# Positive parts of the keys formed by ScalarE in PSUM instead of by VectorE on the way to the sum

## The chip, the cores and the metric

The kernel runs as one program on the 8 NeuronCores of a Trainium2 chip (cores 0 to 3 are one die, 4 to 7 the other). Each core computes the same code on its own rotation of the input. The metric is the device time of the slowest core, in microseconds, for one execution; lower is better.

## What is computed

Two transformer blocks with modulated layer norms. The part that matters here is the first block's attention, four layers deep, on 4096 tokens of width 256. For each layer i, cut to what the change touches:

```python
q = x @ Wq[i] + bq[i]
k = x @ Wk[i] + bk[i]
v = x @ Wv[i] + bv[i]
Q = elu(q) + 1.0
K = elu(k) + 1.0
KV = einsum('nsh,nsh->nh', K, v)      # sum over the tokens
Ksum = sum(K, axis=1)                 # sum over the tokens
V = Q * KV / (Q * Ksum + 1e-06)
a = gelu(gelu(V @ Wo[i] + bo[i]))
x = ln(a + x)
x = ln(gelu(gelu(x @ W1[i] + b1[i]) @ W2[i] + b2[i]) + x)
```

`elu(k) + 1` is `max(k, 0) + exp(min(k, 0))`, where k already holds its bias. After the four layers come a mixture of experts, a gated linear attention and a second mixture of experts. They are untouched.

## The kernel before

Data lies with its channels on partitions: 256 channels are two chunks (KC = 2) of 128 partitions, tokens run along the free dimension. Each core goes over all 4096 tokens in every layer, in nine units of work (u = 0 to 8): two of 256 tokens, then seven of 512. The last layer has units of 320, 512, six of 512 and 192 tokens. 36 units of 2 chunks make 72 executions of each line below that works by chunk.

Products are made in three passes: each operand is split into a high part and a rest (`x_h`, `x_l`, `whi`, `wlo`), and `products` (L121, L122, L126) issues six matmuls per chunk of output. A unit's products are its keys, its values and, for units 0 to 5 (0 and 1 in the last layer), its queries: 36 matmuls with queries, 24 without. The queries of units 6 to 8 come after unit 8, in the layer's `prologue`. This stage, from unit 0 to unit 8, is called the projection below; behind it each layer has its output projection and its feed-forward part ("turns").

PSUM has eight banks of 512 fp32 columns per partition. A product takes a pair of them (two chunks). In the projection three pairs (banks 4, 0 and 2) go round in the order of the products: with queries the keys always have pair 4, the values pair 0, the queries pair 2. `before_in_banks` makes TensorE wait, ahead of a product, for whoever reads the previous content of that pair: `kk_s` for keys (after L935), `kv_done` for values (after L941), `q_read` for queries (after L635). So the keys of unit u+1 wait for `kk_s` of unit u. Where a unit has no queries the pairs shift, and it is the values of unit u that wait for the keys of unit u-1.

Everything is ordered by queues written out by hand, one per engine, each executed in order, with semaphores between them:

- TensorE, per unit: keys, values, queries. The first chunk of the keys waits between its fourth and fifth matmul for `xa_l_s`, the low part of the unit's input.
- ScalarE, per unit: two Relus of the negated product into the buffer `neg` (L622, one for each chunk), one Exp over both chunks (L628), one weight rounding (`whi`, L654) for units 0 to 7; then, for units with queries, two negative parts (L622), Exp (L628) and two positive parts into `pos` (L635). In layers 1 to 3 a few operations of the layer before are put in between (L604, L611).
- VectorE, per unit: `key_value` (L931 twice, L935 twice, L941 twice), then for units with queries `query` (L949, L956), then `high` of unit u+2 (L910), which rounds the next input. At the end of the projection L979 adds up the sums; `value` (L990, L996, L998) begins with it.
- GpSimd, per unit: the low part of the input (L538), which follows L910, and one low part of weights (L528), which follows L654.

In `key_value` L931 adds the bias to the exponential (SBUF to SBUF), and L935 takes the larger of the product in PSUM and minus the bias and adds the first result to it, with a running sum: `max(z, -b) + (e + b)` is `max(z + b, 0) + e`. L941 multiplies the outcome by the values.

Of the kernel before, what the change touches and what calls it, by code (L numbers as in the profile page):

```python
# [24 lines left out]
ALU = mybir.AluOpType  # L25
ACT = mybir.ActivationFunctionType
# [6 lines left out]
KC = D // P  # L33
# [63 lines left out]
def named(sem, prefix, names):  # L97
    return {n: sem(prefix + n) for n in names.split()}
# [7 lines left out]
def wait(eng, sem, count):  # L106

    if count > 0:
        eng.wait_ge(sem, count)
# [255 lines left out]

def layers(nc, m, io):


    ctx = ExitStack()
    with ctx:  # L370
        sem = semaphores(nc, ctx)
# [3 lines left out]
        acc = sb("acc", [P, 4, NL])  # L375
        tot = sb("tot", [P, 4])
        warm = sb("warm", [P, 1])
        nprm = sb("nprm", [P, LAYERS * LCOLS])
        Q = m.wide
        xcur, ps, ident, stage_a = m.xcur, m.ps, m.ident, m.stage_a  # L380
# [3 lines left out]
        with nc.sbuf_tensor("V", [P, KC, T], F32) as V:  # L384
# [14 lines left out]

        stage_b_in = [sem("stage_b_in%d" % i) for i in range(SLOTS)]  # L400
        s = named(sem, "", "high_s low_s next_hi stage_a_free nprm_s "
                  "xa_h_s xa_l_s k_mm v_mm q_mm neg_k neg_q elu_k elu_q q_read plus_s minus_s kk_s kv_done q_done tot_s warm_s "
                  "den_s rec_s v_s v_h_s v_l_s wo_mm g1_s g2_s y1_s tr_a st_a ag_a var_a rs_a nm_a back_a evac_a x_l_s "
                  "w1_mm h_s h_l_s w2_mm f2_s y2_s tr_b st_b ag_b var_b rs_b nm_b back_b evac_b")
        block = ctx.enter_context(nc.Block())
# [5 lines left out]
        def units(L):  # L411

            return TILES if L < LAYERS - 1 else LAST_UNITS
# [5 lines left out]
        def fill(L):  # L419
            return range(6, NL) if L < LAYERS - 1 else range(0)  # L420

        def g_of(L, t):
            return NL * L + t
# [15 lines left out]
        def bank_of(L, kind, u):  # L439

            if kind == "q" and u in fill(L):
                return (6, 0, 6)[u - fill(L).start]
            return (4, 0, 2)[PRODUCTS[L].index((kind, u)) % 3]
# [15 lines left out]
        def neg_of(L, kind, u):  # L459

            n = ELUS.index((kind, g_of(L, u)))
            earlier_one = None
            if n >= R_NEG:
                of, g = ELUS[n - R_NEG]
                earlier_one = (s["kv_done"], g + 1) if of == "k" else (s["q_done"], g + 1)
            return neg[:, n % R_NEG], earlier_one

        def turns_before(L, u):

            a, w = units(L)[u]  # L470
            return max(i for i, (b, _) in enumerate(TILES) if b < a + w) + 1
# [12 lines left out]
        def vec(L, name, c, table=None):  # L484
            a = L * LCOLS + LAYER_COLS[name] + c
            return (m.prm if table is None else table)[:, a:a + 1]
# [106 lines left out]
        def _(act):  # L593
# [20 lines left out]
            def negatives(L, kind, u):  # L614
                w, g, bank = units(L)[u][1], g_of(L, u), bank_of(L, kind, u)
                out, free = neg_of(L, kind, u)
                bias, mm, done = ("bk", s["k_mm"], s["neg_k"]) if kind == "k" else ("bq", s["q_mm"], s["neg_q"])
                if free:
                    act.wait_ge(*free)
                for c in range(KC):  # L620
                    act.wait_ge(mm, KC * g + c + 1)
                    act.activation(out[:, c, 0:w], ps[:, bank + c, 0:w], ACT.Relu, bias=vec(L, bias, c, nprm), scale=-1.0).then_inc(done, 1)  # L622

            def exponentials(L, kind, u):
                w, g = units(L)[u][1], g_of(L, u)
                out, _ = neg_of(L, kind, u)
                act.wait_ge(s["neg_" + kind], KC * (g + 1))
                act.activation(out[:, :, 0:w], out[:, :, 0:w], ACT.Exp, scale=-1.0).then_inc(s["elu_" + kind], 1)  # L628

            def positives(L, u):  # L630
                w, g, bank = units(L)[u][1], g_of(L, u), bank_of(L, "q", u)

                wait(act, s["q_done"], g)
                for c in range(KC):
                    act.activation(pos[:, c, 0:w], ps[:, bank + c, 0:w], ACT.Relu, bias=vec(L, "bq", c)).then_inc(s["q_read"], 1)  # L635

            def keys(L, u):
                negatives(L, "k", u)
                exponentials(L, "k", u)

            def queries(L, u):
                negatives(L, "q", u)
                exponentials(L, "q", u)
                positives(L, u)
# [44 lines left out]
            def prologue(L):  # L689
                late = fill(L)  # L690
                if late:
                    queries(L, late[0])
                v_high(L, 0, 0)
                if late:
                    negatives(L, "q", late[1])
                    exponentials(L, "q", late[1])
                v_high(L, 0, 1)
                gelu_table()
                gelus_a(L, 0)
                if late:  # L700
                    positives(L, late[1])
                    negatives(L, "q", late[2])
                    exponentials(L, "q", late[2])
                evac_norm_a(L, 0)
                gelu_table()
# [190 lines left out]
        def _(dve):  # L896
            def high(L, u):
                (a, w), (hi, _) = units(L)[u], slot(u)
                if u == 6:
                    wait(dve, s["w2_mm"], FC * g_of(L, 0))  # L900
                elif u >= 2:

                    dve.wait_ge(*products_of_unit(L, {7: 3, 8: 4}.get(u, u - 2)))
                elif L:

                    dve.wait_ge(s["w1_mm"], FC * (g_of(L, 0) - 1 + u))
                if L:

                    dve.wait_ge(s["evac_b"], g_of(L - 1, 0) + turns_before(L, u))
                dve.tensor_copy(hi[:, :, 0:w], xcur[:, :, a:a + w]).then_inc(s["xa_h_s"], 1)  # L910
# [15 lines left out]
            def key_value(L, u):  # L926
                g, w = g_of(L, u), units(L)[u][1]
                e, _ = neg_of(L, "k", u)
                dve.wait_ge(s["elu_k"], g + 1)
                for c in range(KC):  # L930
                    k = dve.tensor_scalar(e[:, c, 0:w], e[:, c, 0:w], vec(L, "bk", c), None, ALU.add)  # L931
                k.then_inc(s["plus_s"], 1)
                dve.wait_ge(s["plus_s"], g + 1)
                for c in range(KC):
                    k = dve.scalar_tensor_tensor(out=e[:, c, 0:w], in0=ps[:, bank_of(L, "k", u) + c, 0:w], scalar=vec(L, "bk", c, nprm), in1=e[:, c, 0:w],  # L935
                                                 op0=ALU.max, op1=ALU.add, accum_out=acc[:, c, u:u + 1])
                k.then_inc(s["kk_s"], 1)
                dve.wait_ge(s["kk_s"], g + 1)
                dve.wait_ge(s["v_mm"], g + 1)
                for c in range(KC):  # L940
                    k = dve.scalar_tensor_tensor(out=e[:, c, 0:w], in0=ps[:, bank_of(L, "v", u) + c, 0:w], scalar=vec(L, "bv", c), in1=e[:, c, 0:w],  # L941
                                                 op0=ALU.add, op1=ALU.mult, accum_out=acc[:, KC + c, u:u + 1])
                k.then_inc(s["kv_done"], 1)
# [1138 lines left out]
def build_program():  # L2082
    nc = bass.Bass("TRN2", target_bir_lowering=False)
    io = {name: nc.dram_tensor("in_" + name, shape, F32, kind="ExternalInput").ap() for name, shape in INPUTS.items()}
    out = nc.dram_tensor("out_y", (KC, P, T), F32, kind="ExternalOutput").ap()
    gate_rows = nc.dram_tensor("gate_rows", (E0, WIN), F32, kind="Internal").ap()
    with ExitStack() as ctx:
        m = shared(nc, ctx)
        setup(nc, m, io)
        layers(nc, m, io)  # L2090
        with ExitStack() as gla:

            m.state_in = gla.enter_context(nc.sbuf_tensor("state_in", [P, KC, P], F32))
            m.gla_h, m.gla_l = (gla.enter_context(nc.sbuf_tensor(n, [P, 4 * KC * D], F32R)) for n in ("gla_h", "gla_l"))
            experts(nc, m, io, gate_rows)

            m.wf_h = gla.enter_context(nc.sbuf_tensor("wf_h", [P, WF_PIECES * WF_PIECE], F32R))
            gated_attention(nc, m, io)
            routed_ffn(nc, m, io, out)
    return nc  # L2100
# [61 lines left out]
```

## Time and profile before

| | |
|---|---|
| time, median of 3 runs | 1705.52 us (1703.39 to 1781.42) |
| the profiled execution's own time | 1704.0 us |
| its span on the slowest core (core 3) | 1702.5 us |
| spans of the eight cores | 1696.5 to 1702.5 us |
| granted TensorE clock, mean by core | 0.897 to 0.910 of full |
| busy on the slowest core | TensorE 82%, VectorE 59%, ScalarE 52%, GpSimd 41% |

The span runs from the first to the last instruction of a core; the execution's own time lies 1.5 us above it. Busy shares are averages over stages with different limits, so they say little about one stage. The run of 1781.42 us is a disturbed one.

### The profile page before, as it was taken

What the parts mean: (1) busy time and instruction counts of PE and PEld (TensorE: products, weight loads), DVE (VectorE), ACT (ScalarE), POOL (GpSimd) and SP (SyncE); (2) the same over time, 40 slices, a digit from 0 to 9 for tenths busy, and PEclk for the clock granted to TensorE, in tenths of its full rate; (3) what the DMA queues carried; (4) which work ended last, traced back from release to release, by engine and by line L of the source; (5) the groups of instructions that cost most, each with busy time, mean ns of one, the idle gap of its engine ahead of it and who ended that gap; (6) DMA issues with size and microseconds to landing.
All of it is one profiled execution on the core that took longest, in us unless ns stands there. A gap on an engine that the chain in (4) does not pass through costs nothing. (4 is left out here: it accounts for less than half of the span.)

```text
span 1702.5 us, 22272 instructions; the slowest of 8 cores (1696.5 to 1702.5 us)
## 1 busy us (share of the span) xinstructions
PE 1399.6 (82%) x6702; PEld 1143.9 (67%) x6702; DVE 1004.4 (59%) x1801; ACT 885.8 (52%) x1423; POOL 697.1 (41%) x527
## 2 busy tenths in 40 slices
PE   7887599998885799998876799989757699865496
PEld 7766577777765677777656677768555588754274
DVE  6577576662677466653885567645952476746221
ACT  2556365655656366656664465566343576634211
POOL 2432245445433255454423455545423484315111
PEclk9988699999897699999997899999978799987598
DMA  6110000000110000000100000000030244021000
GB/s 194 50 49 8 1 1 1 1 1 0 44 31 1 1 1 1 1 1 7 46 24 1 1 1 1 1 1 13 13 122 1 66 140 113 37 88 40 1 0 13
DMA packets 15803, 47.49 MB, mean 28 GB/s; under 512 B 1204, under 2 KB 6716, under 8 KB 12872
## 3 DMA queue, kind: packets, MB, share of 16 engines
q1 hardware_dynamic: 15688, 46.07, 8.9%
q8 instruction: 58, 0.95, 0.2%
q14 instruction: 57, 0.47, 0.1%
HBM read 45.52 MB, written 0.55 MB: 27 GB/s over the span
## 5 line engine op out<-in xcount | busy, mean ns | idle before, releaser
L121 PE MATMUL ps<-x_h,whi 128*128 128x512 f32 (+2 forms) x824 | 327.8, 401 | 58.2 <-DVE neg L935 30.6
L570 POOL TENSOR_TENSOR h_l<-hf,h_h 128x512 fp32r<-128x512 f32 (+2 forms) x232 | 276.5, 1197 | 225.9 <-ACT h_h L719 225.9
L716 ACT ACTIVATE hf<-ps,prm 128x512 f32<-128x512 f32 (+2 forms) x232 | 149.1, 643 | 325.5 <-PE ps L126 207.0
L122 PE MATMUL ps<-x_h,wlo 128*128 128x512 f32 (+2 forms) x824 | 314.5, 385 | 0.0
L126 PE MATMUL ps<-x_l,whi 128*128 128x512 f32 (+2 forms) x824 | 250.9, 388 | 8.3 <-POOL x_l L538 4.2
L121 PEld LDWEIGHTS ps<-x_h,whi 128*128 128x128 f32 x824 | 168.3, 204 | 100.4 <-issue 75.6
L126 PEld LDWEIGHTS ps<-x_l,whi 128*128 128x128 f32 x824 | 157.2, 204 | 46.8 <-issue 21.0
L122 PEld LDWEIGHTS ps<-x_h,wlo 128*128 128x128 f32 x824 | 169.2, 205 | 23.7
L861 PE MATMUL ps<-h_h,whi 128*128 128x512 f32 (+2 forms) x464 | 174.4, 379 | 0.0
L862 PE MATMUL ps<-h_h,wlo 128*128 128x512 f32 (+2 forms) x464 | 173.2, 377 | 0.0
L865 PE MATMUL ps<-h_l,whi 128*128 128x512 f32 (+2 forms) x464 | 137.7, 379 | 30.0 <-POOL h_l L570 30.0
L996 DVE RECIPROCAL V<-V 128x512 f32<-128x512 f32 (+2 forms) x50 | 155.6, 3112 | 4.9
L719 ACT ACTIVATE h_h<-ps,prm 128x512 fp32r<-128x512 f32 (+2 forms) x232 | 148.3, 639 | 0.0
L622 ACT ACTIVATE neg<-ps,nprm 128x512 f32<-128x512 f32 (+3 forms) x130 | 81.1, 640 | 122.2 <-PE ps L126 122.0
L865 PEld LDWEIGHTS ps<-h_l,whi 128*128 128x128 f32 x464 | 84.8, 196 | 51.8 <-issue 36.9
L548 POOL TENSOR_TENSOR v_l<-V,v_h 128x512 fp32r<-128x512 f32 (+2 forms) x50 | 60.0, 1200 | 138.0 <-ACT v_h L665 138.0
L538 POOL TENSOR_TENSOR x_l<-xcur,x_h 128x1024 fp32r<-128x1024 f32 (+3 forms) x32 | 67.9, 2127 | 109.8 <-DVE x_h L910 109.8
L861 PEld LDWEIGHTS ps<-h_h,whi 128*128 128x128 f32 x464 | 92.2, 199 | 15.8
L862 PEld LDWEIGHTS ps<-h_h,wlo 128*128 128x128 f32 x464 | 91.6, 197 | 15.7
L931 DVE TENSOR_SCALAR neg<-neg,prm 128x512 f32<-128x512 f32 (+3 forms) x72 | 79.0, 1139 | 38.9 <-ACT neg L628 38.9
L221 POOL TENSOR_TENSOR rstd_b<-veps_b,minus_half 128x4 f32<-128x4 f32 (+2 forms) x36 | 48.3, 1342 | 128.3 <-DVE veps_b L209 100.6
L915 DVE TENSOR_TENSOR f<-f,x 128x1024 f32<-128x1024 f32 (+2 forms) x29 | 42.5, 1464 | 73.0 <-ACT f L604 73.0
(324 smaller groups left out, 2841.1 us busy)
## 6 DMA issues: line engine op xcount, KB each, us to landing
xcur<-in_wmoe SPq DMA_DIRECT2D x9, 1024.0 KB, 5.3
stage_b<-in_wl SPq DMA_DIRECT2D x16, 320.0 KB, 2.9
wide<-in_wmoe SPq DMA_DIRECT2D x5, 1024.0 KB, 5.4
xt<-in_x SPq DMA_DIRECT2D x8, 512.0 KB, 6.5
stage_b<-in_wl SPq DMA_DIRECT2D x16, 256.0 KB, 2.6
xcur<-in_wf SPq DMA_DIRECT2D x4, 1024.0 KB, 11.3
wide<-in_wmod SPq DMA_DIRECT2D x2, 1536.0 KB, 12.9
stage_a<-in_wl SPq DMA_DIRECT2D x4, 768.0 KB, 6.2
```

Source lines behind the costliest of these rows:

```text
L121: pe.matmul(out, wh, mh, start=start and i == 0, stop=False)
L122: pe.matmul(out, wl, mh, start=False, stop=False)
L126: mm = pe.matmul(out, wh, ml, start=False, stop=stop and i == k - 1)
L570: pool.tensor_tensor(h_l[:, n % R_HH, 0:w], hf[:, n % R_HF, 0:w], h_h[:, n % R_HH, 0:w].bitcast(F32), ALU.subtract).then_inc(s["h_l_s"], 1)
L622: act.activation(out[:, c, 0:w], ps[:, bank + c, 0:w], ACT.Relu, bias=vec(L, bias, c, nprm), scale=-1.0).then_inc(done, 1)
L716: act.activation(hf[:, n % R_HF, 0:w], ps[:, n % R_BANK, 0:w], ACT.Gelu_apprx_tanh, bias=vec(L, "b1", n))
L719: act.activation(h_h[:, n % R_HH, 0:w], ps[:, n % R_BANK, 0:w], ACT.Gelu_apprx_tanh, bias=vec(L, "b1", n)).then_inc(s["h_s"], 1)
L861: pe.matmul(ps[:, 2 + c, 0:w], wh, h_h[:, n % R_HH, 0:w], start=n == 0, stop=False)
L862: pe.matmul(ps[:, 2 + c, 0:w], wl, h_h[:, n % R_HH, 0:w], start=False, stop=False)
L865: mm = pe.matmul(ps[:, 2 + c, 0:w], weight(whi, W_2, n, D, c), h_l[:, n % R_HH, 0:w], start=False, stop=n == FC - 1)
L931: k = dve.tensor_scalar(e[:, c, 0:w], e[:, c, 0:w], vec(L, "bk", c), None, ALU.add)
L996: dve.reciprocal(out, out).then_inc(s["rec_s"], 1)
```

## The change

ScalarE, after the two negative parts of a unit's keys, applies Relu with the bias to the same product and writes the result over it in PSUM (`key_positives`, two instructions per unit). They are put ahead of the Exp. Each waits for the negative part of its chunk. VectorE no longer adds the bias to the exponential; it waits for both the Exp and the positive parts, and adds the exponential to what stands in PSUM, with the running sum as before. Queries, values and all else stay.

```diff
+            def key_positives(L, u):
+
+                w, g, bank = units(L)[u][1], g_of(L, u), bank_of(L, "k", u)
+                for c in range(KC):
+                    act.wait_ge(s["neg_k"], KC * g + c + 1)
+                    act.activation(ps[:, bank + c, 0:w], ps[:, bank + c, 0:w], ACT.Relu, bias=vec(L, "bk", c)).then_inc(s["pos_k"], 1)
+
@@
             def keys(L, u):
                 negatives(L, "k", u)
+                key_positives(L, u)
                 exponentials(L, "k", u)
@@ key_value
                 dve.wait_ge(s["elu_k"], g + 1)
+                dve.wait_ge(s["pos_k"], KC * (g + 1))
                 for c in range(KC):
-                    k = dve.tensor_scalar(e[:, c, 0:w], e[:, c, 0:w], vec(L, "bk", c), None, ALU.add)
-                k.then_inc(s["plus_s"], 1)
-                dve.wait_ge(s["plus_s"], g + 1)
-                for c in range(KC):
-                    k = dve.scalar_tensor_tensor(out=e[:, c, 0:w], in0=ps[:, bank_of(L, "k", u) + c, 0:w], scalar=vec(L, "bk", c, nprm), in1=e[:, c, 0:w],
-                                                 op0=ALU.max, op1=ALU.add, accum_out=acc[:, c, u:u + 1])
+                    k = dve.scalar_tensor_tensor(out=e[:, c, 0:w], in0=ps[:, bank_of(L, "k", u) + c, 0:w], scalar=1.0, in1=e[:, c, 0:w],
+                                                 op0=ALU.mult, op1=ALU.add, accum_out=acc[:, c, u:u + 1])
                 k.then_inc(s["kk_s"], 1)
```

## Rows read from the trace of the kernel before

**Rows 1.** The page, part 1: busy time, share and instructions of each engine.

```profile
PE 1399.6 (82%) x6702; PEld 1143.9 (67%) x6702; DVE 1004.4 (59%) x1801; ACT 885.8 (52%) x1423; POOL 697.1 (41%) x527
```

**Rows 2.** Waits, whole span: who waited for whom; us in total, times, longest.

```profile
PE ps L121 <- DVE neg L935: 37.4, 21, 4.6
```

**Rows 3.** Timeline of PE: start, us, engine, line, operation; idle time before, releaser.

```profile
66.92 0.77 PE L121 MATMUL ps<-x_h,whi 128*128 128x512 f32 x1 [4.61 <-DVE neg L935]
...
77.26 0.39 PE L121 MATMUL ps<-x_h,whi 128*128 128x512 f32 x1
...
78.66 0.40 PE L121 MATMUL ps<-x_h,whi 128*128 128x512 f32 x1
...
88.76 0.77 PE L121 MATMUL ps<-x_h,whi 128*128 128x512 f32 x1 [2.97 <-DVE neg L935]
...
438.68 0.47 PE L121 MATMUL ps<-x_h,whi 128*128 128x512 f32 x1 [2.80 <-DVE neg L935]
...
812.83 0.47 PE L121 MATMUL ps<-x_h,whi 128*128 128x512 f32 x1 [2.46 <-DVE neg L935]
...
823.61 0.47 PE L121 MATMUL ps<-x_h,whi 128*128 128x512 f32 x1 [1.31 <-DVE neg L935]
```

**Rows 4.** One line's instructions over the span: durations in ns, min/median/max.

```profile
L935 DVE SCALAR_TENSOR_TENSOR neg<-ps,nprm,neg x72: 414/747/752, 55.8 to 1232.7; 128x512 f32<-128x512 f32 x56, 128x256 f32<-128x256 f32 x12, 128x320 f32<-128x320 f32 x2, 128x192 f32<-128x192 f32 x2
```

**Rows 5.** Timeline of ACT, layer 0, end of unit 2 and keys of unit 3.

```profile
77.52 0.69 ACT L622 ACTIVATE neg<-ps,nprm 128x512 f32<-128x512 f32 x1 [0.71 <-PE ps L126]
78.30 1.06 ACT L628 ACTIVATE neg<-neg 128x1024 f32<-128x1024 f32 x1
79.27 1.25 ACT L635 ACTIVATE pos<-ps,prm 128x512 f32<-128x512 f32 x2
80.41 1.27 ACT L622 ACTIVATE neg<-ps,nprm 128x512 f32<-128x512 f32 x2
81.77 1.06 ACT L628 ACTIVATE neg<-neg 128x1024 f32<-128x1024 f32 x1
82.73 0.72 ACT L654 ACTIVATE whi<-stage_b 128x640 fp32r<-128x640 f32 x1
```

**Rows 6.** Timeline of POOL and DVE in the same stretch.

```profile
82.60 2.41 POOL L538 TENSOR_TENSOR x_l<-xcur,x_h 128x1024 fp32r<-128x1024 f32 x1 [6.40 <-DVE x_h L910]
...
84.95 1.73 POOL L528 TENSOR_TENSOR wlo<-stage_b,whi 128x640 fp32r<-128x640 f32 x1
...
82.94 4.04 DVE L931 TENSOR_SCALAR neg<-neg,prm 128x512 f32<-128x512 f32 x2 [0.48 <-ACT neg L628]
87.08 0.75 DVE L935 SCALAR_TENSOR_TENSOR neg<-ps,nprm,neg 128x512 f32<-128x512 f32 x1
```

**Rows 7.** Timeline of DVE and POOL elsewhere in layer 0.

```profile
96.27 0.88 DVE L931 TENSOR_SCALAR neg<-neg,prm 128x512 f32<-128x512 f32 x2 [3.54 <-ACT neg L628]
...
118.45 1.48 POOL L528 TENSOR_TENSOR wlo<-stage_b,whi 128x512 fp32r<-128x512 f32 x1 [0.67 <-ACT whi L654]
...
118.88 0.75 DVE L935 SCALAR_TENSOR_TENSOR neg<-ps,nprm,neg 128x512 f32<-128x512 f32 x1
```

**Rows 8.** Waits of PE in the last layer's projection (1187 to 1232 us).

```profile
PE ps L121 <- DVE neg L935: 4.3, 4, 1.4
PE ps L126 <- POOL x_l L538: 2.7, 4, 0.9
PE ps L126 <- POOL h_l L538: 1.2, 1, 1.2
```

**Rows 9.** Timeline of DVE: L979, the end of the four projections.

```profile
133.97 0.19 DVE L979 TENSOR_REDUCE tot<-acc 128x4 f32<-128x36 f32 x1
...
506.23 0.19 DVE L979 TENSOR_REDUCE tot<-acc 128x4 f32<-128x36 f32 x1
...
876.97 0.19 DVE L979 TENSOR_REDUCE tot<-acc 128x4 f32<-128x36 f32 x1
...
1234.18 0.19 DVE L979 TENSOR_REDUCE tot<-acc 128x4 f32<-128x36 f32 x1
```

More of the change, by code:

```diff
@@ L401, in layers @@
         s = named(sem, "", "high_s low_s next_hi stage_a_free nprm_s "
-                  "xa_h_s xa_l_s k_mm v_mm q_mm neg_k neg_q elu_k elu_q q_read plus_s minus_s kk_s kv_done q_done tot_s warm_s "
+                  "xa_h_s xa_l_s k_mm v_mm q_mm neg_k neg_q pos_k elu_k elu_q q_read minus_s kk_s kv_done q_done tot_s warm_s "
                   "den_s rec_s v_s v_h_s v_l_s wo_mm g1_s g2_s y1_s tr_a st_a ag_a var_a rs_a nm_a back_a evac_a x_l_s "
```

## The prediction, as it was made before the changed kernel had run

> **What bounds the kernel now.** I read the page first. TensorE is busy 82% of the span, and no other engine comes near it [rows 1]; so the other engines matter only where they make TensorE wait. The chain that ended last follows just the final 4% of the span here, and says nothing about the projections. The view that does is the list of waits: TensorE sat idle 37.4 us, 21 times, until L935 had read the keys [rows 2]. The timeline of TensorE shows where: once per unit or once in two units of every projection, at the keys of the next unit, because that product goes into the banks that L935 reads [rows 3]. The idle time isn't the whole loss. Six matmuls normally take 78.66 - 77.26 = 1.40 us, so one takes 0.23 us; behind the waits of 4.61 and 2.97 us the matmul row is twice as long (0.77 against 0.39 us), which is TensorE at 1.2 GHz instead of 2.4 [rows 3].
>
> Then I asked why L935 is late. In unit 3 of layer 0 the two L931 take 4.04 us together; elsewhere the same pair takes 0.88 us [rows 6, 7]. The slow pair starts at 82.94, after L538 on GpSimd (82.60 to 85.01) and ends at 86.98, just after L528 (84.95 to 86.68) [rows 6]. So each L931 ends when one GpSimd operation ends: VectorE's SBUF-to-SBUF operation waits for it. L935 doesn't: at 118.88 it lies inside an L528 and takes its usual 0.75 us [rows 7], and over all 72 its longest is 752 ns [rows 4]. The Trainium skill (GPSIMD Engine Reference, Specifications) says that GpSimd shares its SBUF interfaces with VectorE, with contention for instructions in a two-port mode or with two SBUF inputs. By that rule L931 is exposed and L935, with one input in PSUM, is not; the trace agrees.
>
> **The change, part by part.** I walk one unit of 512 tokens with queries. T is the end of its queries on TensorE; the rows give T = 77.26 for unit 2, where the next unit's keys begin [rows 3].
>
> Before: the second negative part starts at T + 0.26, the Exp at T + 1.04, the positive parts at T + 2.01, the keys' negative parts at T + 3.15, their Exp at T + 4.51, its end at T + 5.57 [rows 5]. L931 begins 0.11 later and takes 4.04; L935 begins at T + 9.82, takes two starts of 0.67 and 0.75 us (it would end at T + 11.24) and TensorE resumes 0.26 later, at T + 11.50 = 88.76 [rows 3, 6]. The work of TensorE is 6 x 1.395 = 8.37 us for a unit. The difference is the wait of 2.97 us.
>
> Removed: 72 L931. Where GpSimd runs, a pair costs 4.04 + 0.10 us on this chain; where it doesn't, 0.88 + 0.10 [rows 6, 7].
>
> Added: 72 Relus on ScalarE, PSUM to PSUM, which the trace doesn't have. The nearest row is L635: the same Relu of the same banks, written to SBUF, two starts in 1.14 us, 0.57 each [rows 5]. I take 0.57. Against the gap of 1.36 us between the keys' first negative part and the Exp (0.57 + 0.69 + 0.10 of handing over), the new order has four starts of 0.57 and no gap, since the Exp's wait is over by then: 2.32 us, or +0.96. From above: if two of them don't overlap each costs 0.69 + 0.09 = 0.78 (a full L622, and the step from its end to L628 [rows 5]), +1.4 in all. From below, half of the Exp's 0.97 us for twice the columns, 0.48; that would bring the keys forward by 0.2 us, where TensorE isn't ready for them. The Trainium skill (ScalarE: Activation LUTs, Step-by-step: what each stage is for) calls PSUM the lower-latency destination for ScalarE. By it my lower bound would be the right one and the sum would stay, to within 1 us; no row before shows such a write.
>
> The new walk: the Exp of the keys ends at T + 5.57 + 0.96 = T + 6.53, L935 runs from T + 6.64 to T + 8.06, `kk_s` gives a start at T + 8.32 to 8.42 with the second wait on VectorE. TensorE wants T + 8.37. So the wait of 2.97 us goes to about 0.05. The slack is nil: whatever is added to ScalarE's chain above this comes back in full.
>
> What is late next? ScalarE's own load per unit is 7.5 us (neg 1.2, pos 1.14, Exp 0.97, weights 0.63, neg 1.36, Exp 0.97, pos 1.14, as distances between starts [rows 5]), under 8.37. The low input of unit u+2 is ready at T + 7.75 (85.01), needed after four matmuls of the keys at T + 9.3 [rows 6]. L941 ends near T + 9.8, its banks are wanted at T + 11.2. None binds. Where a unit has no queries two things do. Unit 7's keys are wanted at T5 + 5.63, T5 being the end of unit 5's queries, but its low input comes at T5 + 7.95; so they end at T5 + 9.8 and unit 8's at T5 + 15.5. From there the Exp ends after 0.26 + 0.57 + 1.14 + 1.06 = 3.0, L935 and L941 take 0.11 + 1.42 + 0.25 + 1.42, and L979 starts at T5 + 22.0.
>
> Now the sum, layer by layer, against the starts of L979 [rows 9].
> - Layer 0: unit 2's keys, which start at 66.92, follow 256-column keys of unit 1 whose pair of L931 took 4 us too; without it, and with 0.75 more on ScalarE, they start at 63.4. T2 = 71.8, T5 = 71.8 + 3 x 8.42 = 97.1, L979 at 119.1 instead of 133.97: 14.9 us. TensorE still idles some 1.1 us before unit 2; if its clock falls behind that, 1.7 to 2.5 us of it are lost. I keep 12.5.
> - Layer 1: unit 2 waits for VectorE, which is busy with the statistics of the layer before, so only 0.5 us go there: 438.68 becomes 438.2 [rows 3]. T2 = 438.2 + 8.37 + 0.8 (transposes of the last tile) + 1.7 (clock; an estimate from layer 0: some eight matmuls at 0.43 instead of 0.23 us, since the wait ahead stays over 2 us) = 449.1, T5 = 474.4, L979 at 496.4 instead of 506.23: 9.8 us.
> - Layer 2: 812.83 becomes 812.4 [rows 3]; T2 = 821.6, T5 = 846.8, L979 at 868.8 instead of 876.97: 8.2 us. The clock is full there already: the row behind the wait of 1.31 us at 823.61 has 0.47, not 0.77 [rows 3].
> - Layer 3: units 2 to 8 have no queries. The waits are 4.3 + 2.7 + 1.2 = 8.2 us [rows 8]. Left over: unit u+2's low input comes 9.8 us after the end of unit u's keys and 1.86 us before the end of its own, so two units take 11.7 instead of 11.16, some 0.3 us per unit or 1.5 in five. VectorE is 2 us behind at the end, because two pairs of L931 stand in a row there; that goes. 8.7 us.
>
> Together 12.5 + 9.8 + 8.2 + 8.7 = 39.2 us. Nothing behind the four L979 changes: their work begins with L979 and neither the queries nor the turns are touched. The profiled execution took 1704.0 us, 1.5 below the median of the runs shown; 1704.0 - 39 = **1665 us**, 2.3% less. A change of 2%, 34 us here, is about what a measurement of this kernel can tell from none.
>
> **The rivals.**
> - *Most of it, but ScalarE binds.* At 0.78 us for each new Relu, the start of the next keys moves from T + 8.42 to T + 8.8. Some 12 units of the layers 0 to 2 pay 0.4 us each, the ends of the four projections as much again: 39 - 7 = 32 us, 1672. A second handover (Exp waits, VectorE's two waits) at 0.1 per unit adds 3. For: the slack is nil. Against: L635 overlaps its neighbour. 1670 to 1677.
> - *The contention moves.* L949, L956 and L910 go from SBUF to SBUF as well. If the earlier `kk_s` shifts L949 into an L538 or L528, it takes up to 2.4 us more, L910 and L538 follow, and the low input comes at T + 10.35 instead of 7.95, 1 us too late. In 14 units that is 14 us: 1679. Against: in the walk L538 and L528 fill T + 5.3 to T + 9.4, which is T' + 1.0 for the next unit, and L949 starts at T' + 2.1. By the skill's rule above L956, with two SBUF inputs, is exposed too; at T + 3.4 to T + 4.6 it is 0.7 us clear.
> - *More than forecast.* The clock keeps full in layers 0 and 1 (+4 to 5 us), unit 7's low input comes earlier (+1.5 us in each of three layers): 1655.
> - *Slower.* The new Relus are far dearer than any row suggests, say because a read and a write of one bank don't overlap. Place: ScalarE between keys' negative parts and Exp. With p for one, the keys start at T + 8.42 + 2 (p - 0.57). Two units took 88.76 - 66.92 = 21.84 us before, 10.9 each [rows 3], so from p = 1.8 us on the kernel is slower; at p = 2.4, 1.2 us in each of 27 units gives 1704 + 32 = 1736.
> - *It doesn't do what it says.* If L935 with a multiply instead of a maximum were slower than 0.75, or took over L931's waiting for GpSimd, the 4 us would stay and ScalarE's 0.96 come on top: 36 x 0.96 = 35 us, 1739. Against: [rows 4], and its operands lie as before. It counts with the slower case.
>
> **How the numbers follow.** Forecast (1655 to 1670) 0.55, ScalarE binds (1670 to 1677) 0.18, contention moves or something else keeps half (1677 to 1690) 0.13, more than forecast (below 1655) 0.09, slower than before or no gain 0.05. The bound for "faster by over 2%" is 1671; it takes the forecast, the better case and a small part of the second: 0.66. Within 2%: 0.30. Slower by over 2%: 0.04. The range leaves out the tails on both sides: 1652 to 1684.
>
> **What would show it.** No L931; 72 ScalarE rows `ps<-ps` of about 0.69 us, 0.57 from start to start. L935 still at 0.75, at L949 no rows over 1.3 us. The wait of TensorE for L935 falls from 37.4 us to below 12, with the 2 to 2.5 us ahead of unit 2 in layers 1 and 2 still there. L979 at about 121, 484, 846 and 1195. A new wait of TensorE for L538 at unit 7, some 1.4 us. It is wrong if the new rows last over 0.8 us, if L538 makes TensorE wait in most units, or if the clock falls in places where it was full.

## The result, and the profile after

| | before | after |
|---|---|---|
| ratio of the times, 95% interval | 1 | 0.9727 [0.9708, 0.9746] |
| the profiled execution's own time | 1704.0 us | 1659.8 us |
| its span, slowest core | 1702.5 us (core 3) | 1658.3 us (core 7) |
| TensorE waits for the keys' reader | 37.4 us, 21 times | 7.8 us, 7 times |

The kernel is 2.7% faster. Of the changed kernel's four own executions two fell in the chip's disturbed state (1734 and 1738 us), which is why their plain median, 1697 us, isn't used; run again for the experiments it had a median of 1660.2 us and a ratio of 0.9731 [0.9716, 0.9745].

The page of the changed kernel, part 1, answers to [rows 1]. VectorE lost 81 us of busy time, ScalarE gained 32, and TensorE has 14 us less at the same count of matmuls, which goes with the clock below.

```profile
PE 1385.5 (84%) x6702; PEld 1138.0 (69%) x6702; DVE 923.0 (56%) x1729; ACT 917.7 (55%) x1495; POOL 692.8 (42%) x527
```

Its list of waits, against [rows 2]:

```profile
PE ps L121 <- DVE neg L939: 7.8, 7, 2.0
```

The best single view of what happened is the busy time over the four projections, each from the first matmul of unit 0's keys to the start of L979 (L983 after). Columns: stretch, its length, busy time of PE, PEld, DVE, ACT and POOL, the granted clock, DMA share, GB/s. First the kernel before:

```profile
49.50:133.97 84.47, 72.38 (x300) 59.13 (x301) 56.99 (x111) 44.80 (x67) 31.83 (x18) 0.90 0.18 54
425.10:506.20 81.10, 70.30 (x317) 56.99 (x316) 58.72 (x123) 47.51 (x71) 31.46 (x18) 0.92 0.13 40
799.60:877.00 77.40, 66.09 (x321) 53.25 (x320) 64.09 (x124) 48.41 (x72) 31.45 (x18) 1.00 0.14 42
1168.80:1234.20 65.40, 54.30 (x257) 42.85 (x255) 58.51 (x116) 34.38 (x50) 31.75 (x18) 1.00 0.06 17
sum 308.37, PE 263.06 PEld 212.22 DVE 238.31 ACT 175.09 POOL 126.49; mean PE 65.77 PEld 53.06 DVE 59.58 ACT 43.77 POOL 31.62
```

Then the changed one:

```profile
51.40:120.70 69.30, 66.26 (x304) 55.12 (x304) 38.19 (x93) 53.31 (x86) 30.91 (x18) 1.00 0.22 66
413.10:481.80 68.70, 64.69 (x320) 53.55 (x319) 41.87 (x105) 55.76 (x90) 30.30 (x18) 1.00 0.17 47
774.60:843.30 68.70, 64.66 (x321) 53.57 (x320) 41.91 (x106) 55.79 (x90) 30.31 (x18) 1.00 0.15 47
1136.00:1191.60 55.60, 52.86 (x257) 43.32 (x255) 35.47 (x98) 42.95 (x68) 30.46 (x18) 1.00 0.07 20
sum 262.30, PE 248.47 PEld 205.57 DVE 157.43 ACT 207.80 POOL 121.97; mean PE 62.12 PEld 51.39 DVE 39.36 ACT 51.95 POOL 30.49
```

The reader is to see three things.

First, the projections lost 308.4 - 262.3 = 46.1 us, and the whole execution 44.2: everything happened here. The 2 us between the two numbers aren't a loss elsewhere. The two profiles show different cores, 3 before and 7 after, each the slowest of its execution. As a mean of the eight cores, each with its own projections, these went from 306.0 to 261.7 us and the spans from 1699.9 to 1655.5: 44.3 of 44.4 us.

Second, the three like projections were 84, 81 and 77 us long and are 69 each.

Third, the clock column of layers 0 and 1 went from 0.90 and 0.92 to 1.00, where layers 2 and 3 had been all along. (In the changed kernel layer 0 reads 0.94 to 0.96 on cores 0, 3, 4 and 6. That lies ahead of unit 2: from 60 us on all eight cores read 1.00 in layers 0 and 1.) What the lower clock had cost can be read in layer 1 of the kernel before, because there the cores differ. The waits of TensorE for L935 are the same, 10.7 us on core 3 and on core 0. But cores 0 and 4 kept the full clock and took 78.1 us, and the five cores at 0.92 took 81.1 to 81.3. Core 0, same columns:

```profile
426.55:504.60 78.05, 66.26 (x321) 53.37 (x320) 64.66 (x124) 48.35 (x72) 31.43 (x18) 1.00 0.13 41
```

So some 3 of the 12.4 us that layer 1 gained are clock, and the rest is waiting. Neither the first matmul behind a wait nor the length of the wait tells whether the clock falls. At 438.68 the first one takes 0.47 us [rows 3], as at full clock, but from 1 us later until about 443 they take 0.63:

```profile
440.50 0.63 PE L121 MATMUL ps<-x_h,whi 128*128 128x512 f32 x1
```

Cores 0 and 4 kept the full clock behind the same wait of 2.8 us. Behind the wait of 2.97 us ahead of unit 4 of layer 0, where core 3 is at half [rows 3], cores 1, 2 and 5 kept it too. What decides between them no run here shows.

One unit of the changed kernel, against [rows 5, 6]; first ScalarE and VectorE in layer 0, with T = 73.88 the end of unit 2's queries:

```profile
74.92 1.06 ACT L627 ACTIVATE neg<-neg 128x1024 f32<-128x1024 f32 x1
75.89 1.25 ACT L641 ACTIVATE pos<-ps,prm 128x512 f32<-128x512 f32 x2
77.03 1.26 ACT L621 ACTIVATE neg<-ps,nprm 128x512 f32<-128x512 f32 x2
78.17 1.25 ACT L634 ACTIVATE ps<-ps,prm 128x512 f32<-128x512 f32 x2
79.31 1.09 ACT L627 ACTIVATE neg<-neg 128x1024 f32<-128x1024 f32 x1
...
80.58 0.69 DVE L939 SCALAR_TENSOR_TENSOR neg<-ps,neg 128x512 f32<-128x512 f32 x1 [1.50 <-ACT neg L627]
81.19 0.69 DVE L939 SCALAR_TENSOR_TENSOR neg<-ps,neg 128x512 f32<-128x512 f32 x1
```

and GpSimd, whose two operations fill the same stretch as before:

```profile
79.22 2.40 POOL L537 TENSOR_TENSOR x_l<-xcur,x_h 128x1024 fp32r<-128x1024 f32 x1 [5.52 <-DVE x_h L917]
81.58 1.58 POOL L527 TENSOR_TENSOR wlo<-stage_b,whi 128x640 fp32r<-128x640 f32 x1
```

The new Relus (L634) start 0.57 us apart; from the first negative part to the Exp it is 79.31 - 77.03 = 2.28 us, 2.32 were forecast. L939 begins at T + 6.70 (forecast T + 6.64) while L537 is running, and isn't held up. TensorE starts the keys of units 2, 3, 4 and 5 in an even beat of 8.4 us, against [rows 3]; what is left of its waits is mainly the one ahead of unit 2 (here, in layer 1 and in layer 2) and one for L537 in unit 7:

```profile
65.44 0.47 PE L121 MATMUL ps<-x_h,whi 128*128 128x512 f32 x1 [1.26 <-DVE neg L939]
...
73.88 0.40 PE L121 MATMUL ps<-x_h,whi 128*128 128x512 f32 x1
...
82.25 0.40 PE L121 MATMUL ps<-x_h,whi 128*128 128x512 f32 x1
...
90.65 0.39 PE L121 MATMUL ps<-x_h,whi 128*128 128x512 f32 x1
...
106.91 0.47 PE L126 MATMUL ps<-x_l,whi 128*128 128x512 f32 x1 [1.20 <-POOL x_l L537]
...
425.72 0.47 PE L121 MATMUL ps<-x_h,whi 128*128 128x512 f32 x1 [1.97 <-DVE neg L939]
```

The ends of the projections, which the forecast put at 121, 484, 846 and 1195, against [rows 9]:

```profile
120.68 0.19 DVE L983 TENSOR_REDUCE tot<-acc 128x4 f32<-128x36 f32 x1
...
481.80 0.19 DVE L983 TENSOR_REDUCE tot<-acc 128x4 f32<-128x36 f32 x1
...
843.28 0.19 DVE L983 TENSOR_REDUCE tot<-acc 128x4 f32<-128x36 f32 x1
...
1191.57 0.19 DVE L983 TENSOR_REDUCE tot<-acc 128x4 f32<-128x36 f32 x1
```

### The profile page after: what moved, and what is told of

It reads as the page before. It is cut to its first block and busy times, and to the rows that moved or that the text cites. A ratio compares the mean times of both kernels' runs of the same rounds, so it can differ in the third digit from the quotient of the medians.

```text
span 1658.3 us, 22344 instructions; the slowest of 8 cores (1653.3 to 1658.3 us)
## 1 busy us (share of the span) xinstructions
PE 1385.5 (84%) x6702; PEld 1138.0 (69%) x6702; DVE 923.0 (56%) x1729; ACT 917.7 (55%) x1495; POOL 692.8 (42%) x527
## 5 line engine op out<-in xcount | busy, mean ns | idle before, releaser
L121 PE MATMUL ps<-x_h,whi 128*128 128x512 f32 (+2 forms) x824 | 323.2, 395 | 35.8 <-ACT x L689 20.9
L537 POOL TENSOR_TENSOR x_l<-xcur,x_h 128x1024 fp32r<-128x1024 f32 (+3 forms) x32 | 67.7, 2120 | 78.9 <-DVE x_h L917 78.9
L221 POOL TENSOR_TENSOR rstd_a<-veps_a,minus_half 128x4 f32<-128x4 f32 (+2 forms) x37 | 36.8, 995 | 118.6 <-DVE veps_a L209 102.2
```

Of the source, the lines that this page charges most:

```text
L121: pe.matmul(out, wh, mh, start=start and i == 0, stop=False)
L221: return pool.tensor_tensor(rstd[:, 0:nb], veps[:, 0:nb], m.minus_half[:, 0:nb], ALU.pow)
```

## The experiments

The theory is that VectorE's SBUF-to-SBUF addition waits for GpSimd, that this wait and not the amount of VectorE's work held TensorE, and that ScalarE's new Relus just fit. "Projections" is the sum of the four stretches measured as above, from each kernel's own profile.

| run | time, median of all its runs | ratio, 95% interval | projections |
|---|---|---|---|
| before | 1705.1 to 1705.7 us | 1 | 308.4 us |
| changed, again | 1660.2 us | 0.9731 [0.9716, 0.9745] | 262.0 us |
| no bias addition, no new Relus | 1655.8 us | 0.9705 [0.9682, 0.9727] | 256.4 us |
| bias addition from PSUM instead | 1671.0 us | 0.9793 [0.9763, 0.9822] | 274.2 us |
| changed, SBUF operation kept | 1710.0 us | 1.0005 [0.9968, 1.0042] | 314.2 us |
| changed, Relu twice | 1676.6 us | 0.9822 [0.9793, 0.9852] | 275.6 us |
| changed, scalar from a tile | 1661.7 us | 0.9744 [0.9731, 0.9757] | 263.7 us |
| changed, input of unit 7 early | 1660.2 us | 0.9734 [0.9721, 0.9747] | 260.3 us |
| that, positives by chunk | 1659.9 us | 0.9740 [0.9727, 0.9752] | 259.6 us |

**The addition taken out, and nothing else.** From the kernel before:

```diff
-                for c in range(KC):
-                    k = dve.tensor_scalar(e[:, c, 0:w], e[:, c, 0:w], vec(L, "bk", c), None, ALU.add)
-                k.then_inc(s["plus_s"], 1)
-                dve.wait_ge(s["plus_s"], g + 1)
```

> The kernel before with only the 72 bias additions of L931 taken out and nothing given to ScalarE; the keys' sum leaves the bias of the keys out once. Theory (the 4 us pairs behind GpSimd were the whole delay, ScalarE's new Relus cost 0.96 us of a chain that then just fits): the keys' result comes at T + 7.1 instead of T + 8.1, TensorE doesn't wait for it either way, so only the four ends of the projections gain 1 us each and the last layer a little: 1653 to 1659 us, within 6 us of the changed kernel. Rival (the new Relus cost TensorE something in every unit): more than 10 us below the changed kernel, 1650 or less. Rival (the gain came from ScalarE's part, by the banks or the order): above 1680.

Measured 1655.8 us. The whole gain comes with the removal. The new Relus cost what lies between the two kernels, and that is not something in every unit: 4 us in the time, where the intervals of the two ratios overlap, and 5.6 us in the projections (262.0 against 256.4), 1.1 to 1.6 us in each.

**As many operations in the same place, but reading PSUM.** From the kernel before; the product counts for nothing (times 0.0) and the bias is left out:

```diff
-                    k = dve.tensor_scalar(e[:, c, 0:w], e[:, c, 0:w], vec(L, "bk", c), None, ALU.add)
+                    k = dve.scalar_tensor_tensor(out=e[:, c, 0:w], in0=ps[:, bank_of(L, "k", u) + c, 0:w], scalar=0.0, in1=e[:, c, 0:w],
+                                                 op0=ALU.mult, op1=ALU.add)
```

> The kernel before, with L931 replaced by a scalar_tensor_tensor that reads PSUM (times 0.0) and the exponential; the bias of the keys is left out of it. VectorE then does more work than before (0.69 instead of 0.44 us of each, +0.5 us per unit) but with no operation from SBUF to SBUF alone there. Theory (L931 waits for GpSimd): the pair takes 1.3 us wherever GpSimd is, the keys' result lets TensorE go on at T + 8.9 against 8.37 wanted: waits of 0.5 us in some 12 units, the ends 0.3 later each: 1664 to 1674 us. Rival (what pays is less work for VectorE): slower than before, 1706 to 1722.

Measured 1671.0 us. This is the sharpest of the runs: VectorE again has 72 operations where L931 stood, each of them longer than an undisturbed L931 (0.68 us against 0.44), and the kernel is 2% faster than before (ratio 0.9793). The line of the new operation over the span (durations in ns, min/median/max):

```profile
L931 DVE SCALAR_TENSOR_TENSOR neg<-ps,neg x72: 348/681/695, 55.9 to 1198.6; 128x512 f32<-128x512 f32 x56, 128x256 f32<-128x256 f32 x12, 128x320 f32<-128x320 f32 x2, 128x192 f32<-128x192 f32 x2
```

And one pair that lies inside L538, in the timeline:

```profile
78.14 2.41 POOL L538 TENSOR_TENSOR x_l<-xcur,x_h 128x1024 fp32r<-128x1024 f32 x1 [6.08 <-DVE x_h L910]
80.50 1.56 POOL L528 TENSOR_TENSOR wlo<-stage_b,whi 128x640 fp32r<-128x640 f32 x1
...
78.47 1.29 DVE L931 SCALAR_TENSOR_TENSOR neg<-ps,neg 128x512 f32<-128x512 f32 x2 [0.48 <-ACT neg L628]
```

None of the 72 takes over 0.70 us, where a pair from SBUF took 4.04 [rows 6].

This run changes two things at once, where the operand lies and the kind of operation (scalar_tensor_tensor for tensor_scalar). Rows of the kernel before tell them apart. L956 is a scalar_tensor_tensor with both inputs in SBUF; three of its 29, in the prologues, start beside L548 on GpSimd, and they take 1.68, 1.74 and 1.74 us where the median is 1.23:

```profile
512.88 0.73 POOL L548 TENSOR_TENSOR v_l<-V,v_h 128x256 fp32r<-128x256 f32 x1 [1.97 <-ACT v_h L665]
...
512.96 1.74 DVE L956 SCALAR_TENSOR_TENSOR wide<-neg,pos 128x1024 f32<-128x1024 f32 x1 [0.18 <-DVE neg L949]
```

So this kind of operation is held up too when both inputs lie in SBUF, which leaves the input in PSUM as what spares L935, L939 and the operation of this run.

**ScalarE's new work, with VectorE's old.** From the changed kernel:

```diff
                 dve.wait_ge(s["elu_k"], g + 1)
+                for c in range(KC):
+                    k = dve.tensor_scalar(e[:, c, 0:w], e[:, c, 0:w], 1.0, None, ALU.mult)
+                k.then_inc(s["plus_s"], 1)
+                dve.wait_ge(s["plus_s"], g + 1)
                 dve.wait_ge(s["pos_k"], KC * (g + 1))
```

> The changed kernel with a pair of SBUF-to-SBUF operations (times 1.0) put back where L931 stood, so ScalarE's new work is added and nothing is taken from VectorE. The values are the same. Theory (the end of the pair is set by the end of GpSimd's L537 and L527, not by its start): although it starts 1 us later it ends with GpSimd as before; TensorE's waits come back nearly whole: 1695 to 1712 us, near the kernel before and not 35 us above it. Rival (the pair costs its own 0.98 us and no more): 1660 plus 1 us in some 20 units, 1678 to 1686. Second rival (both costs add up): 1725 or more.

Measured 1710.0 us, which by the interval of the ratio can't be told from the time before, with one half of the change in and 72 more instructions on ScalarE. The timeline of GpSimd and of the pair on VectorE:

```profile
83.18 2.41 POOL L537 TENSOR_TENSOR x_l<-xcur,x_h 128x1024 fp32r<-128x1024 f32 x1 [5.55 <-DVE x_h L917]
85.53 1.75 POOL L527 TENSOR_TENSOR wlo<-stage_b,whi 128x640 fp32r<-128x640 f32 x1
...
84.46 3.10 DVE L938 TENSOR_SCALAR neg<-neg 128x512 f32<-128x512 f32 x2 [1.43 <-ACT neg L627]
```

The pair's line over the span:

```profile
L938 DVE TENSOR_SCALAR neg<-neg x72: 251/428/2608, 56.4 to 1239.5; 128x512 f32<-128x512 f32 x56, 128x256 f32<-128x256 f32 x12, 128x320 f32<-128x320 f32 x2, 128x192 f32<-128x192 f32 x2
```

And TensorE's wait for what follows it:

```profile
PE ps L121 <- DVE neg L943: 37.9, 19, 4.9
```

The pair starts later in its unit than before and lasts 3.10 us instead of 4.04: it ends at 87.56, 0.28 behind L527 at 87.28. Its end belongs to GpSimd, so the 1 us that ScalarE adds ahead of it in each of 36 units costs little: the projections are 5.8 us longer than before, not 35, and TensorE's wait is back at 37.9 us.

**ScalarE's slack.** From the changed kernel, in `key_positives`:

```diff
-                    act.activation(... ACT.Relu, bias=vec(L, "bk", c)).then_inc(s["pos_k"], 1)
+                    act.activation(... ACT.Relu, bias=vec(L, "bk", c)).then_inc(s["once_k"], 1)
+                for c in range(KC):
+                    act.wait_ge(s["once_k"], KC * g + c + 1)
+                    act.activation(ps[:, bank + c, 0:w], ps[:, bank + c, 0:w], ACT.Relu).then_inc(s["pos_k"], 1)
```

> The changed kernel with two more Relus per unit on ScalarE, over the positive parts in PSUM (same values). Theory (ScalarE's chain has no slack, so what is added comes back in full): 1.14 us in each of 12 units with queries, 0.5 us in five of the last layer, 1.1 us at each of four ends: 15 to 25 us above the changed kernel, 1675 to 1685. Rival (VectorE or the low input sets the pace now and ScalarE has room): less than 6 us above it.

Measured 1676.6 us, 16 more than the changed kernel. ScalarE's chain has no room, but "in full" is wrong. TensorE's timeline, keys of units 2 to 6 of layer 0:

```profile
65.29 0.47 PE L121 MATMUL ps<-x_h,whi 128*128 128x512 f32 x1 [1.49 <-DVE neg L942]
...
73.93 0.47 PE L121 MATMUL ps<-x_h,whi 128*128 128x512 f32 x1
...
83.00 0.47 PE L121 MATMUL ps<-x_h,whi 128*128 128x512 f32 x1 [0.46 <-DVE neg L942]
...
91.64 0.47 PE L121 MATMUL ps<-x_h,whi 128*128 128x512 f32 x1
...
100.70 0.47 PE L121 MATMUL ps<-h_h,whi 128*128 128x512 f32 x1 [0.46 <-DVE neg L942]
```

The steps are 8.64, 9.07, 8.64 and 9.06 us, 8.85 on average against 8.39: the added 0.95 us of a unit (two of these Relus start 0.48 us apart) cost 0.46. My reading of it, which no run tests: a wait of TensorE ahead of unit u's keys moves everything of unit u back, but ScalarE and VectorE go on with their older work meanwhile and are on time for unit u+1; the two units of a pair share the price, 0.25 and 0.68 us here. An alternation stood in the kernel before too, 2.97 us ahead of unit 4 and none ahead of unit 3, but only where the clock had fallen: core 0 in layer 1, at full clock, waited 1.3 to 1.7 us ahead of each of units 3 to 6. Layer 3, without queries, pays more (59.9 against 55.6 us).

**The scalar of L939.** From the changed kernel:

```diff
-                    k = dve.scalar_tensor_tensor(... scalar=1.0, in1=e[:, c, 0:w],
-                                                 op0=ALU.mult, op1=ALU.add, ...)
+                    k = dve.scalar_tensor_tensor(... scalar=m.minus_half[:, 0:1], in1=e[:, c, 0:w],
+                                                 op0=ALU.max, op1=ALU.add, ...)
```

> The changed kernel with L939 taking its scalar from a tile in SBUF (maximum with -0.5, which leaves the positive parts as they are) instead of the constant 1.0. The changed kernel's L939 takes 0.69 us where L935 took 0.75. Theory (the 0.06 us are the scalar's source, and lie on the chain): L939 is back at 0.75 us, the kernel 1 to 3 us slower than the changed one. Rival (the 0.06 us come from elsewhere): L939 stays at 0.69.

The line over the span in the changed kernel, then in this one:

```profile
L939 DVE SCALAR_TENSOR_TENSOR neg<-ps,neg x72: 352/687/693, 57.6 to 1190.2; 128x512 f32<-128x512 f32 x56, 128x256 f32<-128x256 f32 x12, 128x320 f32<-128x320 f32 x2, 128x192 f32<-128x192 f32 x2
```

```profile
L939 DVE SCALAR_TENSOR_TENSOR neg<-ps,minus_half,neg x72: 412/748/752, 57.2 to 1190.3; 128x512 f32<-128x512 f32 x56, 128x256 f32<-128x256 f32 x12, 128x320 f32<-128x320 f32 x2, 128x192 f32<-128x192 f32 x2
```

The 0.06 us per instruction are back with the scalar from SBUF. The projections are 1.7 us longer, the ratio 0.9744 against 0.9731, with intervals that overlap: the size fits, the time alone doesn't show it. This run changes the operation (maximum for multiply) together with the scalar's source, and no run has a maximum with a constant; that the scalar's source decides rests on L945 too, an addition and a multiplication with a tile's scalar, at 0.75 us in both kernels.

> The changed kernel once more, on the same chip as the other three, for their comparison: 1658 to 1662 us.

1660.2 us; its profile is the second row of the table.

**The input of unit 7 early.** From the changed kernel, in VectorE's `project`:

```diff
+                early = u == 5 and u in beside(L)
+                if early:
+                    dve.wait_ge(*products_of_unit(L, u))
+                    high(L, u + 2)
                 if u in beside(L):
                     query(L, u)
-                if u + 2 < NL:
+                if u + 2 < NL and not early:
                     high(L, u + 2)
```

> The changed kernel with VectorE rounding the input of unit 7 ahead of the queries of unit 5 instead of behind them, in layers 0 to 2. Theory (the wait of 1.20 us of TensorE for L537 in these layers is on the path, and nothing waits soon for the queries of unit 5): the three waits go, 3 to 4 us faster than the changed kernel. Rival (the -1 of the queries, an SBUF-to-SBUF operation, now meets L537 on GpSimd and pushes the sums of unit 6 back): no gain or a loss of 1 to 3 us.

No gain that can be measured. TensorE's wait in unit 7 is gone, and a new one stands in unit 8, where the input comes no earlier than before; the -1 of the queries does meet L537 and takes 2.71 us, but no wait of TensorE ahead of the next keys comes of it:

```profile
99.38 2.40 POOL L537 TENSOR_TENSOR x_l<-xcur,x_h 128x1024 fp32r<-128x1024 f32 x1 [1.36 <-DVE x_h L917]
...
99.63 2.71 DVE L953 TENSOR_SCALAR neg<-neg 128x1024 f32<-128x1024 f32 x1 [0.39 <-ACT neg L627]
...
110.33 0.47 PE L126 MATMUL ps<-x_l,whi 128*128 128x512 f32 x1 [0.66 <-POOL x_l L537]
```

The projections are 1.7 us shorter in sum, of 3.6 hoped for, and the time doesn't show even those. The expectation of 3 to 4 us was wrong.

**Positive parts by chunk.** On top of that one, for units without queries:

```diff
+                for c in range(KC):
+                    act.wait_ge(s["k_mm"], KC * g + c + 1)
+                    act.activation(out[:, c, 0:w], ps[:, bank + c, 0:w], ACT.Relu, bias=vec(L, "bk", c, nprm), scale=-1.0).then_inc(s["neg_k"], 1)
+                    act.wait_ge(s["neg_k"], KC * g + c + 1)
+                    act.activation(ps[:, bank + c, 0:w], ps[:, bank + c, 0:w], ACT.Relu, bias=vec(L, "bk", c)).then_inc(s["pos_k"], 1)
+                act.activation(out[:, :, 0:w], out[:, :, 0:w], ACT.Exp, scale=-1.0).then_inc(s["elu_k"], 1)
```

> The kernel of the run before this one, and in units without queries ScalarE does each chunk's positive part right behind its negative part, while the second chunk's product still runs. Theory (there the chain starts with the end of the second chunk, so one Relu less lies behind it): 0.35 us at each of four ends and something in the last layer, 1 to 3 us faster. Rival (the handing over between the two Relus of one chunk, 0.2 us each, eats it): within 1 us.

0.7 us less in the projections, nothing in the time; 1 to 3 us were expected. Neither of the last two is better than the changed kernel by its ratio.

## Where the prediction was right and where not, point by point

- *What bounds the kernel.* Shown. TensorE's waits for L935 were the lever, and GpSimd was behind them: with an operation from PSUM in that place the kernel takes 1671 us, with one from SBUF 1710, and L956 shows that the kind of operation isn't the reason. In the four projections of the kernel before 19 of the 36 pairs took 1.64 to 4.32 us, and each of the 19 ended 0.15 to 0.30 us behind the end of a GpSimd operation; the other 17 took 0.55 to 1.03. What was held up is an addition that starts while GpSimd is working; one that had begun before kept its time (the second of the pair at 96.27 ran from 96.67 to 97.15, and an L528 began at 96.83). No run moved GpSimd's work instead.
- *What is added.* 0.57 us per Relu and +0.96 us to the Exp: measured 0.57 and 2.28 - 1.36 = +0.92. The 0.57 for a write to PSUM equals that of L635 to SBUF, to the 0.01 us of the rows. The Trainium skill (ScalarE: Activation LUTs, Step-by-step: what each stage is for) has PSUM as the lower-latency destination. The length of the single row does differ that way (median 662 ns for L634 against 672 for L635), though by nothing that counts here.
- *What is late next.* The wait for L538 in unit 7 was forecast at 1.4 us and is 1.20; the wait ahead of unit 2 stays in layers 1 and 2 (1.97 and 2.00 us). TensorE's beat is 8.39 us against 8.42.
- *The sum.* This is where the size was off. Forecast against measured by projection: 12.5 and 15.2, 9.8 and 12.4, 8.2 and 8.7, 8.7 and 9.8 us; 39.2 and 46.1 in sum. (As means of the eight cores the measured four are 13.8, 11.6, 9.2 and 9.8, in sum 44.3.) The mis-sized term is the clock. I took off 2.4 us in layer 0 and 1.7 in layer 1 for a lower clock behind the wait ahead of unit 2; behind these waits, of 1.26 and 1.97 us on core 7, the clock reads 1.00 in both layers on all eight cores. That is 4.1 us of what is missing. The rest is small change: L939 at 0.69 instead of 0.75 us, the beat, and layer 3, where two waits of 0.4 and one of 0.3 us are left where I had 1.5.
- *How the clock was read.* The prediction takes the length of the first matmul behind a wait for it (layer 2, at 823.61). It comes out right there, but not at 438.68, as shown with the profile above.
- *"Whatever is added to ScalarE's chain comes back in full"* was wrong by a factor of two; the run with the Relus twice shows it. The rivals' prices built on it (5 us for dearer Relus, the threshold of 1.8 us for a slower kernel) were too steep.
- *The contention moves.* It did, once: L953 in unit 1 of layer 0 takes 1.58 us where it took 0.42, beside L527. I had forecast no row over 1.3 us. TensorE doesn't wait for it.
- *"Nothing behind the four L979 changes"* held. As means of the eight cores the projections lost 44.3 us and the spans 44.4. From core to core the stretches between the projections differ by more than the 2 us between 46.1 and 44.2 (874.4 and 877.9 us in sum for cores 3 and 7 of the changed kernel), so a difference of that size between single cores says nothing.

## What to carry to other kernels

Before counting how much work an engine has, look for an operation whose duration varies between instances of one shape, and lay it beside the other engines: pairs at 0.88 here and up to 4.3 us there were worth 46 us, and an operation 50% longer that doesn't wait for GpSimd recovered three quarters of it. On a path that alternates between two buffers' worth of work, price a delay by following two units, not one. A wait that lowers TensorE's clock costs more than its length: with 10.6 to 10.8 us of waits for L935 everywhere, layer 1's projection took 78.1 us on the cores that kept the clock and 81.1 to 81.3 on those that lost it for a time. And before a few microseconds are looked for, the mean over the cores should be set beside the slowest core, which needn't be the same one in two kernels.

## What the runs showed of the hardware

- VectorE's tensor_scalar from SBUF to SBUF, started while a GpSimd tensor_tensor runs, ends 0.15 to 0.30 us behind that operation's end, one instruction per GpSimd operation: up to 2.61 us for 512 columns (kernel before), where the median is 0.43 us (the run with the SBUF operation kept). A scalar_tensor_tensor with both inputs in SBUF is held up too: L956 1.74 us beside L548, median 1.23. With one input in PSUM and one in SBUF it isn't touched: 72 of them within 348 to 695 ns (the addition from PSUM).
- The same scalar_tensor_tensor on 512 columns takes 0.69 us with a constant for its scalar and 0.75 us with one from a tile in SBUF (the changed kernel and the scalar from a tile; the operation differs too, multiply against maximum).
- ScalarE's Relu over its own input in PSUM starts every 0.57 us on 512 columns with a bias from a tile, and every 0.48 us without one (Relu twice).
- TensorE kept its full clock behind single waits of 1.3 and 2.0 us on all eight cores of the changed kernel. Behind a wait of 4.6 us it was at half [rows 3]; behind waits of 2.8 and 3.0 us in the kernel before it fell on some cores and stayed full on others.
